# Attention on one core: value products issued one key tile at a time instead of two

## The diff under test

Each V step now holds the products of one key tile (four products, eight records) instead of two, and each string of STEPS has two V: the old one after three U S pairs, and a new one four pairs later, ahead of the last pair. The same products run in the same order. The Z steps stay where they were, behind the first V of a string. The last key tile of a group is now multiplied in the first V of the next group, where two were before.

```diff
-        STEPS = ["USUSUSVZUSUSUSUSUS", "USUSUSVZUSUSUSUSUS", "USUSUSVUSUSUSUSUS", "USUSUSVUSUSUSUSUS",
-                 "USUSUSVZUUSUSUSUSUS", "USUSUSVUUSUSUSUSUS", "SSSVZTSUSUSUSUSUU", "USUSUSVZUSUSUSUSUS"]
+        STEPS = ["USUSUSVZUSUSUSUSVUS", "USUSUSVZUSUSUSUSVUS", "USUSUSVUSUSUSUSVUS", "USUSUSVUSUSUSUSVUS",
+                 "USUSUSVZUUSUSUSUSVUS", "USUSUSVUUSUSUSUSVUS", "SSSVZTSUSUSUSUVSUU", "USUSUSVZUSUSUSUSVUS"]
...
-                        def products(j):
-
-                            if j == 0:
+                        def products(kt):
+
+                            if kt < 0:
                                 if not (first and g == 0):
-                                    for kt in (KT - 2, KT - 1):
-                                        values(L, (g - 1) * KT + kt, (g - 1) % G // QC, kt)
+                                    values(L, (g - 1) * KT + KT - 1, (g - 1) % G // QC, KT - 1)
                                 return
-                            if j == 1:
+                            if kt == 0:
                                 pe.wait_ge(v_ld[u], (L + 1) * 16)
                                 if not (first and g == 0):
                                     pe.wait_ge(o_copied, L * G + g)
-                            for kt in (2 * j - 2, 2 * j - 1):
-                                values(L, g * KT + kt, u, kt)
+                            values(L, g * KT + kt, u, kt)
...
                                 elif step == "V":
-                                    products(j)
+                                    products(2 * j - 1 + STEPS[j][:i].count("V"))
...
-                for kt in (KT - 2, KT - 1):
-                    values(TURNS - 1, (G - 1) * KT + kt, 1, kt)
+                values(TURNS - 1, G * KT - 1, 1, KT - 1)
```

## What the kernel has to compute

```python
attn = jnp.einsum('bhqd,bhkd->bhqk', q, k) * scale
attn = jax.nn.softmax(attn, axis=-1)
out = jnp.einsum('bhqk,bhkd->bhqd', attn, v)
out = out.transpose(0, 2, 1, 3).reshape(B, N, C)
...
x = x + _L0_attn_ref(xn, ...) + _L0_ffn_ref(xn, ...)
```

## Baseline

| | |
|---|---|
| time, median of 3 (lowest to highest) | 5288.91 us (5285.81 to 5292.8) |
| the profiled execution: time, span | 5284.76 us, 5281.8 us |
| granted TensorE clock, mean | 0.987 of full speed |
| TensorE busy (PE) | 5093.4 us (96%) |
| VectorE busy | 3277.4 us (62%) |
| ScalarE busy | 2587.7 us (49%) |
| GpSimd busy (POOL) | 3229.5 us (61%) |
| VectorE row maxima, line 829 | 2503.2 us for 4096 |
| ScalarE exponentials, line 814 | 2212.9 us for 4096 |

### One profiled run, no edit

How to read it: one execution, slowest core, us unless ns; L and a number is a source line. 1 busy time by engine, 2 the same in 40 slices (tenths; PEclk the granted TensorE clock), 3 DMA queues, 4 the chain that set the end, 5 groups by cost and what they waited for, 6 DMA issues and landing times. The chain is left out here.

```text
span 5281.8 us, 83204 instructions
## 1 busy us (share of the span) xinstructions
PE 5093.4 (96%) x25932; PEld 2867.8 (54%) x25932; DVE 3277.4 (62%) x5616; ACT 2587.7 (49%) x4717; POOL 3229.5 (61%) x861
## 2 busy tenths in 40 slices
PE   8999999999899999999999999999999999999979
PEld 6878878787444444444444444444444444444447
DVE  4232232331777777777777777777777777777724
ACT  2121121211366666666656666665666566666631
POOL 1212212122488788778877877887788778778830
PEclk9999999999799999999999999999999999999989
DMA  5343343432402112120202202020220202020047
GB/s 172 91 150 105 99 148 94 140 119 77 95 17 51 28 44 49 25 49 17 51 23 50 49 20 55 17 50 18 55 49 19 55 17 49 19 55 17 7 154 240
DMA packets 186069, 348.49 MB, mean 66 GB/s; under 512 B 17956, under 2 KB 51748, under 8 KB 177448
## 3 DMA queue, kind: packets, MB, share of 16 engines
q1 hardware_dynamic: 185640, 342.99, 23.2%
HBM read 208.19 MB, written 134.22 MB: 65 GB/s over the span
## 5 line engine op out<-in xcount | busy, mean ns | idle before, releaser
L829 DVE TENSOR_REDUCE unit_max<-mx_ps 128x1 f32<-128x512 f32 x4096 | 2503.2, 679 | 918.4 <-PE mx_ps L890 918.4
L766 POOL TENSOR_TENSOR p_pair<-p_sb 128x2048 f32<-128x2048 f32 x512 | 2366.0, 4637 | 781.2 <-PE sum_ps L910 418.3
L814 ACT ACTIVATE p_sb<-st_ps 128x512 f32<-128x512 f32 x4096 | 2212.9, 600 | 1041.4 <-PE st_ps L951 1031.2
L890 PE MATMUL mx_ps<-k_x,q_x 96*128 96x512 f32 x4096 | 1853.6, 461 | 100.6 <-DVE unit_max L829 49.4
L951 PE MATMUL st_ps<-q_x,k_x 97*128 97x512 f32 x4096 | 1629.2, 403 | 8.2 <-ACT p_sb L814 2.3
L890 PEld LDWEIGHTS mx_ps<-k_x,q_x 96*128 96x128 f32 x4096 | 767.5, 190 | 1162.6 <-DVE unit_max L829 836.9
L902 PE MATMUL o_ps<-p_sb,v_sb 128*32 128x512 f32 x8192 | 992.5, 602 | 0.0
L951 PEld LDWEIGHTS st_ps<-q_x,k_x 97*128 97x128 f32 x4096 | 777.6, 190 | 137.1 <-ACT p_sb L814 64.6
L756 POOL TENSOR_TENSOR p_pair<-p_pair 128x2048 f32<-128x2048 f32 x128 | 584.6, 4567 | 10.0
L285 POOL TENSOR_TENSOR h_lo<-h_f,h_hi 128x512 fp32r<-128x512 f32 x128 | 165.1, 1290 | 689.8 <-DVE h_hi L469 689.8
L902 PEld LDWEIGHTS o_ps<-p_sb,v_sb 128*32 128x32 f32 x8192 | 214.6, 109 | 490.8 <-issue 278.9
(11 more groups left out here) (92 smaller groups left out, 3513.4 us busy)
## 6 DMA issues: line engine op xcount, KB each, us to landing
q_x<-q_hi_d SPq DMA_DIRECT2D x128, 256.0 KB, 5.4
k_x<-k_hi_d SPq DMA_DIRECT2D x30, 1024.0 KB, 9.6
xt<-x SPq DMA_DIRECT2D x64, 256.0 KB, 2.7
stage<-w SPq DMA_DIRECT2D x32, 512.0 KB, 5.1
q_hi_d<-qk_hi SPq DMA_DIRECT2D x64, 256.0 KB, 3.0
q_lo_d<-qk_lo SPq DMA_DIRECT2D x64, 256.0 KB, 3.7
k_hi_d<-qk_hi SPq DMA_DIRECT2D x64, 256.0 KB, 2.6
k_lo_d<-qk_lo SPq DMA_DIRECT2D x64, 256.0 KB, 3.3
```

The lines of the kernel that those rows point to most:

```text
L766: pool.tensor_tensor(p_pair[:, slot, :, :], p_sb[:, 2 * i % SLOTS, :, :], p_sb[:, (2 * i + 1) % SLOTS, :, :], ALU.add).then_inc(pair_done, 1)
L814: act.activation(p_sb[:, kt % SLOTS, h, :], st_ps[bank(g, m)][:, :], ACT.Exp, scale=SCALE).then_inc(exp_done, 1)
L829: dve.reduce_max(unit_max[:, n // 4, n % 4:n % 4 + 1], mx_ps[n % 3][:, :], AX.X).then_inc(unit_done, 1)
L890: pe.matmul(mx_ps[n % 3][:, :], q_x[qc][0:R, h, t * P:(t + 1) * P], k_x[u][0:R, h, kc * 512:(kc + 1) * 512], start=True, stop=True).then_i ...
```

## Timing with the edit

The edit saved 2.3% of the run time.

| | before | after |
|---|---|---|
| time, median (lowest to highest) | 5289.35 us (5285.81 to 5292.8) | 5169.25 us (5168.06 to 5173.34) |
| ratio to before | | 0.9774, 95% interval 0.9757 to 0.9791 |
| profiled execution, span | 5281.8 us | 5167.1 us |
| granted TensorE clock, mean | 0.987 | 0.988 |
| TensorE busy | 5093.4 us (96%) | 5031.4 us (97%) |

The change takes 120.1 us off, 2.3%. First the period of a group. Rows 1 contain one turn of the loop over the groups, which costs extra; for the comparison here are seven intervals without one, first of the kernel before, then of the kernel after (transposes of the row maxima, one a group: first and last start).

What follows compares the result with a forecast made beforehand. TensorE bounds the attention stage, partly waiting for VectorE. Per group, -5.5 us of waits + 0.7 staying + 2.7 for switches = -2.1 us, over 64 groups -134 us: 5155 us, 8 times in 10 between 5060 and 5240.

Steps and rivals of the forecast that it cites:

- That TensorE catches up with VectorE inside eight pairs: Between V steps, TensorE fills three banks, then runs at VectorE's pace: 4.74 us where 3.9 to 4.0 would do.
- The price of a switch: Entering and leaving the eight added V steps of a group: 0.34 us each, 2.7 us a group.
- The waits that stay: Of about 5.5 us a group of TensorE waits, 0.5 to 1 us stay, mainly around the transpose.
- A term that I had left unchanged: Transpose and loop in each attention group: some 1 us, within 52.7 us a group without waits.
- That nothing else would move: Attention stage: exponentials for each V were already waited for by the scores ahead, and GpSimd has slack; no change in time.
- The other side: TensorE's waits are mostly semaphore and bank turnaround: only 2 us a group go, switches cost 2.7, giving 5334 us; slower 0.10.

## Review

### Why it came out faster, and where the prediction stood

**The main cause.** TensorE sets the pace of the attention stage, and the change removes waits of TensorE for VectorE's row maxima at the price of more switches between value and score matmuls. Both sides were measured apart. With the row maxima reading half of their columns and the old steps, the kernel took 4955.4 us instead of 5289: the waits for VectorE were worth 334 us. With the same cheap maxima, the changed steps made the kernel slower, 5098.4 against 4955.4 us: the switches cost 143 us net. With full maxima the same steps gain 120 us: the waits for VectorE that they remove outweigh the switches.

**That TensorE catches up with VectorE inside eight pairs, right.** A pair is a unit of plain scores, whose row maxima VectorE takes, and a transposed score tile. It takes TensorE 0.47 us, and the unit's maximum takes VectorE about 0.60 us. Before, the eight pairs between two value steps took up to 4.74 us, 3.95 us with VectorE made cheap. After, four pairs take 2.06 us, start behind start at 0.23 to 0.24 us.

**The price of a switch, right.** I had put 0.34 us on each additional value step, 2.7 us a group, from the spacing of starts around the old steps. The changed kernel shows the same edges: 0.32 us before, 1.00 us for a step of one tile, 0.34 us behind. The two kernels with cheap maxima differ by 54.69 - 52.30 = 2.39 us a group, a little less because the split still saves 0.2 us of waits there. The Trainium skill, TensorEngine Tiling (Array Packing), section Key Properties, says that changing the tiling mode drains TensorE. That fits here: a value step of one tile, in column groups of 32, takes 1.00 us to the next start where scores of the full width follow, but 0.88 us where row sums in the same column groups follow. No run separates a drain from other costs of the switch.

**The waits that stay, mis-sized.** I had expected 0.7 us a group to stay. By the spacing of starts over all plain groups, about 1.5 us stay of 5.8 us: behind the transpose, where three units come in a row, in the two strings with nine units, and, 0.5 us of it, at four transposed scores in a row, which wait for ScalarE to clear their banks. The last were not VectorE's at all: with VectorE made cheap and the old steps, 0.7 us of the 5.8 us stayed. So the split saved 4.3 us of waits instead of 4.8, the switches cost 2.6 us, and the steps within a group gave -1.66 us (57.36 to 55.70 us) and not -2.1 us, 106 us instead of 134 us.

**A term that I had left unchanged.** The prediction put the transpose and the loop at some 1 us a group on both sides, and its 58.2 us a group held one turn of the loop; a plain group took 57.4 us. Each turn of the loop over groups (five in the middle of the stage) costs some us beyond a plain group: 28.8 us in all before, 19.2 us after. TensorE stands still at each, 18.9 us in all before and 10.3 us after. That gives 10 us back, and with it the time came out at 5169 us where 5155 us were forecast. So the miss of 14 us is what two errors of opposite sign leave: 28 us too much hoped from the waits, 10 us of unexpected gain at the loop, and about 4 us in the median times that neither has. That the forecast came this near was partly luck.

**That nothing else would move, right within the groups only.** GpSimd's slack and the waited-for exponentials held. But VectorE's division of the output by the row sums went from 0.77 to 2.19 us, which held nothing up (see below), and the turns of the loop got shorter.

**Where the split pays.** Splitting only some of the strings (13 value steps a group instead of 16 or 8) kept 1.49 of the 1.66 us a group and took 5191.0 us. The three splits left out stand behind a step with row sums, where TensorE waited only 0.40 us before (4.35 us for the eight pairs, 3.95 us undisturbed), about one switch. Where no row sums came first it waited 0.79 us. A string with row sums takes 6.98 us after and 7.06 us before, one without takes 6.11 and 6.59 us. In the stretches with the longer waits VectorE also had two reciprocals of 0.54 us besides its maxima; whether these make the difference was not tested.

**The other side, not met.** The way to a slower time was that the waits were bank turnaround that short blocks don't hide. It would have shown as pairs at 0.60 us in the changed kernel; they run at 0.47 us. But even spacing is needed: sixteen value steps of one tile with the two of a string close together, and seven pairs in a row behind them, took 5330.6 us, 41 us more than before. There the seven pairs still waited 0.27 us a string, where four pairs in most strings of the changed kernel wait for nothing, and the switches were paid in full.

### What to carry to other kernels

When the bottleneck engine runs in bursts and stalls on a slower helper behind a few buffers, count the burst: its length times the difference of the two paces, against what the buffers hold. Breaking the burst evenly with the work that doesn't need the helper removes most of the stall without a buffer more, but each break has its own price, so read both from the spacing of starts and split only where the wait exceeds the switch. Making the helper cheap in both versions is the test that separates gain and price. An idle total of a weight loader is no measure of such waits.

### What the runs showed of the hardware

**A stop at the loop, and a lower clock behind it.** At a turn of the loop TensorE stands still for issue. From TensorE's timeline of the kernel before:

```profile
3224.16 0.40 PE L951 MATMUL st_ps<-q_x,k_x 97*128 97x512 f32 x1
3228.14 0.50 PE L890 MATMUL mx_ps<-k_x,q_x 96*128 96x512 f32 x1 [3.58 <-issue]
...
3229.98 3.29 PE L902 MATMUL o_ps<-p_sb,v_sb 128*32 128x512 f32 x16
```

and after:

```profile
3170.96 0.39 PE L951 MATMUL st_ps<-q_x,k_x 97*128 97x512 f32 x1
3173.55 0.50 PE L890 MATMUL mx_ps<-k_x,q_x 96*128 96x512 f32 x1 [2.21 <-issue]
...
3175.81 1.94 PE L902 MATMUL o_ps<-p_sb,v_sb 128*32 128x512 f32 x8
```

Behind the stop the granted clock falls: windows of the kernel before (3229.3 to 3233 us) and of the one after (3174.3 to 3177.4 us), the eighth figure is the clock.

```profile
3229.30:3233.00 3.70, 3.70 (x19) 0.87 (x21) 1.26 (x3) 1.39 (x3) 0.76 (x1) 0.54 0.02 4
```

```profile
3174.30:3177.40 3.10, 3.10 (x12) 1.08 (x15) 1.85 (x3) 1.77 (x3) 2.37 (x1) 0.50 0.02 5
```

0.50 is the 1.2 GHz level, and a V of two tiles, nearly all of it at this level, takes 3.29 instead of 1.92 us. The stop got shorter with the change: 3.58 to 2.21 us at these two turns, and 18.9 to 10.3 us over all five. In the kernel that was split only in part the five stops add up to 17.7 us, and its turns cost 29.4 us beyond plain groups, as before (28.8 us). So the stops are most of what the turns gave. The low clock lasted about as long at both turns shown, some 3.4 us. It came at all five turns before, 27 us in all, but at only three of five after, 14 us in all, and the length of the stop does not tell which: all five stops after lie between 1.93 and 2.27 us. Why the stop is shorter with the change was not tested.

**A VectorE and a GpSimd instruction that exclude each other.** The division of the output by the row sums (VectorE, two operands from SBUF) takes 0.77 us before and 2.19 us after, in the median. The timelines show why; first VectorE and then GpSimd in the kernel before:

```profile
3038.89 0.75 DVE L849 TENSOR_TENSOR o_inv<-o_raw,o_inv 128x512 f32<-128x512 f32 x1
```

```profile
3039.05 5.02 POOL L766 TENSOR_TENSOR p_pair<-p_sb 128x2048 f32<-128x2048 f32 x1
```

and VectorE and then GpSimd in the kernel after:

```profile
3045.23 2.31 DVE L849 TENSOR_TENSOR o_inv<-o_raw,o_inv 128x512 f32<-128x512 f32 x1
```

```profile
3042.41 4.58 POOL L766 TENSOR_TENSOR p_pair<-p_sb 128x2048 f32<-128x2048 f32 x1
3046.94 5.05 POOL L766 TENSOR_TENSOR p_pair<-p_sb 128x2048 f32<-128x2048 f32 x1
```

Before, it starts as one GpSimd add ends, and the next takes 5.02 us instead of 4.6 us. After, it starts in the middle of an add and ends at 3047.54, 0.6 us behind that add's end. The Trainium skill, SBUF — State Buffer, section "SBUF: two separate sides", calls the pair of ports that the two engines share an exclusive lock, held for the whole instruction; the trace agrees. This is most of VectorE's additional busy time (64 x 1.4 us = 91 of 143 us), a wait rather than work; with the two value steps of a string close together the division was back at 0.75 us, so its moment decides. VectorE is free again at 3047.54, before TensorE starts the next unit at 3047.86, so it holds nothing up there.
